# Last layer of a two-layer mixer kernel: the gates of the even and the odd token tile spread by a pair of matmuls on two row ranges

**Profiler page.** The page is one execution under the profiler, slowest core; times in us unless marked ns, Lnnn a source line. Parts: engine busy times, 40 slices in busy tenths (PEclk is TensorE's granted clock), DMA queues, the critical chain, the costliest instruction groups (busy, mean ns, idle before and its releaser), DMA issues.

```text
span 737.4 us, 10594 instructions
## 1 busy us (share of the span) xinstructions
PE 535.1 (73%) x3796; PEld 339.0 (46%) x3796; DVE 508.6 (69%) x1434; ACT 249.6 (34%) x611; POOL 227.0 (31%) x228
## 2 busy tenths in 40 slices
PE   2479888279679797997761408457818699999995
PEld 2345455158468696875551403344616333333331
DVE  5996855986699999866694397793484455656564
ACT  2543310231331313234421000335274465555541
POOL 4000000047888888877774110000061000000000
PEclk9675755558589898967875558757965799999999
DMA  7100000101201101121111130000000000000000
GB/s 207 28 1 0 1 13 1 45 19 26 40 21 21 21 21 21 21 37 28 33 23 6 26 63 1 0 1 0 1 0 1 1 0 1 16 0 15 1 15 15
DMA packets 24956, 14.61 MB, mean 20 GB/s; under 512 B 13805, under 2 KB 22212, under 8 KB 24644
## 3 DMA queue, kind: packets, MB, share of 16 engines
q1 hardware_dynamic: 20292, 12.40, 6.5%
q0 software_dynamic: 4608, 1.48, 2.7%
HBM read 12.16 MB, written 1.71 MB: 19 GB/s over the span
## 4 chain that ended last, share of the span: by engine, by line
PE 39%; POOL 27%; DVE 20%; issue 9%; ACT 3%; DMA 2%; SPq 0%; DVEq 0%; POOLq 0%
POOL gs L539 26%; PE PS L1183 8%; PE PS L1213 8%; PE PS L1192 3%; PE PS L1116 2%; PE PS L877 2%; PE PS L904 2%; PE PS L895 2%; PE PS L867 2%; PE PS L856 2%; DVE bst L1405 1%; PE PS L1173 1%; PE PS L966 1%; PE PS L1107 1%; DMA xq<-in_x_dram 1%
## 5 line engine op out<-in xcount | busy, mean ns | idle before, releaser
L539 POOL DMA_INDIRECT gs<-table_s_dram,idx x144 | 195.7, 1359 | 45.0 <-issue 43.6
L1885 DVE TENSOR_TENSOR big<-big,PS 128x512 f32<-128x512 f32 x88 | 56.3, 683 | 49.1 <-PE PS L1192 49.1
L1009 PE MATMUL PS<-big 128*128 128x128 fp8e4 x1024 | 68.8, 238 | 19.1 <-DVE big L1640 19.1
L1009 PEld LDWEIGHTS PS<-big 128*128 128x128 fp8e4 x1024 | 67.6, 108 | 20.9 <-DVE big L1640 20.9
L1183 PE MATMUL PS<-xq,keys 64*128 64x512 f32 x256 | 68.2, 649 | 6.0 <-ACT big L788 6.0
L788 ACT ACTIVATE big<-PS,cols 128x512 f32<-128x512 f32 x88 | 53.4, 688 | 51.3 <-PE PS L1183 51.2
L1640 DVE TENSOR_SCALAR big<-oute 128x256 int32<-128x256 int32 x256 | 59.3, 407 | 3.7 <-PE PS L1009 3.6
L992 PE MATMUL PS<-big,msg 128*120 128x276 bf16 (+49 forms) x218 | 35.5, 314 | 21.4 <-DVE big L1684 18.4
L529 POOL PARTITION_ALL_REDUCE gmax<-gmax x1 | 0.4, 391 | 147.2 <-DVE gmax L1558 147.2
L1213 PE MATMUL PS<-big,dst_all 128*64 128x512 f32 x176 | 42.6, 605 | 2.5 <-DVE big L1885 2.5
L1035 PE MATMUL PS<-w,xn 128*128 128x64 f32 x256 | 42.3, 318 | 0.0
(11 more groups left out here) (317 smaller groups left out, 987.0 us busy)
## 6 DMA issues: line engine op xcount, KB each, us to landing
hiT<-rows_dram SPq DMA_DIRECT2D x12, 256.0 KB, 3.3
gs<-table_s_dram,idx POOLq DMA_INDIRECT x144, 2.5
big<-in_L_ffn_edge_index_dram SPq DMA_DIRECT2D x1, 2048.0 KB, 11.2
big<-rows_dram SPq DMA_DIRECT2D x6, 256.0 KB
xq<-in_x_dram SPq DMA_DIRECT2D x2, 512.0 KB, 6.1
keys<-in_L_ffn_W_dram SPq DMA_DIRECT2D x2, 512.0 KB, 6.4
out_dram<-big SPq DMA_DIRECT2D x8, 128.0 KB, 2.4
dst_all<-in_L_ffn_W_dram SPq DMA_DIRECT2D x1, 512.0 KB, 8.0
```

Source lines behind the costliest of these rows:

```text
L539: nc.gpsimd.indirect_dma_start(gs[:, n % RB, j, :], None, table_s, bass.IndirectOffsetOnAxis(idx_s[:, c:c + 1], axis=0)).then_inc(sem(f"ro ...
L1009: ins = mm(count_acc, codes[:, 0, q, :], codes[:, 1, q, :], start=False, stop=False, skip_group_check=True)
L1885: V.tensor_tensor(h, h, PS[:, 3 + m % 2, :], ALU.mult).then_inc(sem("h1_gated"), 1)
```

**Starting point.**

| | us |
|---|---|
| median of 3 runs (lowest to highest) | 739.58 (739.26 to 739.73) |
| profiled execution, its own time | 739.24 |
| its span in the trace | 737.4 |
| busy: PE, DVE, ACT, POOL | 535.1, 508.6, 249.6, 227.0 |

**Computes.**

```python
def _L1_ffn_ref(x, Wg, bg, W1, b1, W2, b2):      # 8 experts, D = 64, H = 256
    xf = x.reshape(-1, D)
    top_w, top_i = jax.lax.top_k(xf @ Wg + bg, 2)
    top_w = jax.nn.softmax(top_w, axis=-1)
    w_dense = jnp.sum(jax.nn.one_hot(top_i, E) * top_w[..., None], axis=1)
    out = 0
    for e in range(E):
        h = jax.nn.gelu(xf @ W1[e] + b1[e], approximate=False)
        out = out + w_dense[:, e:e + 1] * (h @ W2[e] + b2[e])
```

**Change tried.** Three things are kept twice, in partitions 0 to 23 and in partitions 64 to 87: `pick` and `b2s` (SP copies the rows by two small DMAs, once POOL has made them, ahead of the loads of the experts' weights) and the turned gates. `turn_gates` now puts the even tile's gates in rows 0 to 23 and the odd tile's in rows 64 to 87, and ACT copies them by two copies of half the length. `spread(G)` issues both tiles' matmuls one behind the other, the even tile's on rows 0 to 23 and the odd tile's on rows 64 to 87, to the same two banks as before. It stands ahead of the four `second1` of the round before, behind the wait for all four multiplies. The bias parts use the row range of their tile too.

```diff
-        b2s = sb("b2s", [3 * NE1, 3, C], BF16)
+        b2s = sb("b2s", [C + 3 * NE1, 3, C], BF16)
...
-        gT = wide[0:3 * NE1, 6144:8192].bitcast(BF16)
+        gT = wide[0:C + 3 * NE1, 6144:7168].bitcast(BF16)
...
+        def gate_rows(h):
+            return slice(C * h, C * h + 3 * NE1)
+
+        def gates_turned(k, h):
+            return PS[gate_rows(h), 6, 0:P * QT // 4].bitcast(BF16)
...
         def gates_of(n):
-            return gT.rearrange("k (p i h j) -> k p h i j", p=4, i=4, h=2)[:, n // 2, n % 2, :, :]
+            return gT[gate_rows(n % 2), 512 * (n // 2):512 * (n // 2 + 1)]
...
+            sp.wait_ge(sem("weights_split"), 1)
+            for tile in (pick, b2s):
+                sp.dma_start(tile[gate_rows(1), :, :], tile[gate_rows(0), :, :]).then_inc(sem("spread_rows_in"), 16)
             sp.wait_ge(sem("sums_read"), 1)
...
                 act.wait_ge(sem("g_turned"), k + 1)
-                nc.scalar.copy(gT[:, 1024 * k:1024 * (k + 1)], gates_turned(k)).then_inc(sem("gT_made"), 1)
+                for h in range(2):
+                    ins = nc.scalar.copy(gT[gate_rows(h), 512 * k:512 * (k + 1)], gates_turned(k, h))
+                ins.then_inc(sem("gT_made"), 1)
...
-            def spread(g):
-                if g >= 2:
-                    pe.wait_ge(sem("h1_gated"), 4 * (g // 2) - 1 + g % 2)
-                n, k = tokens_chunk(4 * (g // 2) + g % 2)
-                pe.wait_ge(sem("gT_made"), n // 2 + 1)
-                mm(PS[:, 3 + g % 2, :], pick[:, k // NH1, :], gates_of(n), start=True, stop=True)\
-                    .then_inc(sem("g_spread"), 1)
+            def spread(G):
+                if G >= 1:
+                    pe.wait_ge(sem("h1_gated"), 4 * G)
+                for h in range(2):
+                    n, k = tokens_chunk(4 * G + h)
+                    pe.wait_ge(sem("gT_made"), n // 2 + 1)
+                    mm(PS[:, 3 + h, :], pick[gate_rows(h), k // NH1, :], gates_of(n), start=True, stop=True)\
+                        .then_inc(sem("g_spread"), 1)
...
-                        mm(PS[C * h:C * (h + 1), 5 + p % 2, :], b2s[:, j, :], gates_of(n),
+                        mm(PS[C * h:C * (h + 1), 5 + p % 2, :], b2s[gate_rows(h), j, :], gates_of(n),
...
-            for g in range(2):
-                spread(g)
+            spread(0)
             for G in range(M1 // 4):
                 if G % (NE1) == 0:
                     pair_bias(G // NE1)
-                if 2 * G + 2 < M1 // NH1:
-                    spread(2 * G + 2)
                 pe.wait_ge(sem("h1_gated"), 4 * G + 4)
+                if 4 * G + 4 < M1:
+                    spread(G + 1)
                 for m in range(4 * G, 4 * G + 4):
                     second1(m)
-                if 2 * G + 3 < M1 // NH1:
-                    spread(2 * G + 3)
```

More of the change, by code:

```diff
@@ L277, in metaformer @@
         bounds = msg[:, 0:4 * GC].bitcast(I32).rearrange("p (a c) -> p a c", a=2)
-        pick = msg[0:3 * NE1, 0:NE1 * P].rearrange("p (e n) -> p e n", e=NE1)
+        pick = msg[0:C + 3 * NE1, 0:NE1 * P].rearrange("p (e n) -> p e n", e=NE1)
         gparts = msg[:, NE1 * P:NE1 * P + NT * 3 * NE1].rearrange("p (t a e) -> p t a e", t=NT, a=3)
@@ L290, in hidden_bank @@
             return PS[:, (0, 1, 2, 7)[m % 4], :]
-        def gates_turned(k):
-            return PS[0:3 * NE1, 6, :].bitcast(BF16)
+        def gate_rows(h):
+            return slice(C * h, C * h + 3 * NE1)
+        def gates_turned(k, h):
+            return PS[gate_rows(h), 6, 0:P * QT // 4].bitcast(BF16)
         def gates_of(n):
-            return gT.rearrange("k (p i h j) -> k p h i j", p=4, i=4, h=2)[:, n // 2, n % 2, :, :]
+            return gT[gate_rows(n % 2), 512 * (n // 2):512 * (n // 2 + 1)]
         def queries(u):
@@ L508, in split_weights @@
                 n3 = 3 * NE1
-                split(b2x3[:, :], C, [b2s[:, k, :] for k in range(3)], rsc[0:n3, 0, 0:C], rsc[0:n3, 1, 0:C])
+                split(b2x3[:, :], C, [b2s[gate_rows(0), k, :] for k in range(3)], rsc[0:n3, 0, 0:C], rsc[0:n3, 1, 0:C])
                 nc.gpsimd.memset(rsc[:, 0, 0:1], 0.0).then_inc(sem("weights_split"), 1)
@@ L573, in _ @@
             pool.wait_ge(sem("sums_read"), 1)
-            nc.gpsimd.memset(pick[:, :, :], 0.0).then_inc(sem("pick_steps"), 1)
+            nc.gpsimd.memset(pick[gate_rows(0), :, :], 0.0).then_inc(sem("pick_steps"), 1)
             for k in range(3):
                 pool.wait_ge(sem("pick_steps"), k + 1)
-                nc.gpsimd.affine_select(out=pick[:, :, :], in_=pick[:, :, :], compare_op=ALU.not_equal, fill=1.0,
+                nc.gpsimd.affine_select(out=pick[gate_rows(0), :, :], in_=pick[gate_rows(0), :, :], compare_op=ALU.not_equal, fill=1.0,
                                         base=-NE1 * k, pattern=[[-1, NE1], [0, P]], channel_multiplier=1)\
@@ L1222, in turn_gates @@
                     pe.wait_ge(sem("gT_made"), k)
-                for i in range(8):
-                    ins = tr(gates_turned(k)[:, P * i:P * (i + 1)],
-                             gparts[:, 8 * k + i, :, :].rearrange("p a e -> p (a e)"), ident_b[:, :])
+                for i in range(QT):
+                    h = i % 2
+                    ins = tr(gates_turned(k, h)[:, P * (i // 2):P * (i // 2 + 1)],
+                             gparts[:, QT * k + i, :, :].rearrange("p a e -> p (a e)"), ident_b[:, :])
                 ins.then_inc(sem("g_turned"), 1)
             pe.wait_ge(sem("ident_b_made"), 1)
-            pe.wait_ge(sem("weights_split"), 1)
+            pe.wait_ge(sem("spread_rows_in"), 32)
             pe.wait_ge(sem("gates1"), 1)
             turn_gates(0)
-            for g in range(2):
-                spread(g)
+            spread(0)
             for G in range(M1 // 4):
```

**After the run.** The kernel now needs 1.3% less time.

The changed kernel takes 729.33 us (median of 6 runs, 726.73 to 732.94) against 739.42 for the kernel before on the same chips (6 runs, 736.62 to 740.26): ratio 0.987, 95% interval 0.9841 to 0.9899, so 1.3% faster. The forecast was 727.8, range 725.0 to 731.3. The profiled execution took 729.8, its span is 727.2.

What follows compares the result with a forecast made beforehand. TensorE's queue was taken to bound the kernel up to round 28, DVE the last three rounds. Start +0.5, rounds -8.5, last rounds -3.2, turning -0.6 sum to -11.8: 727.4 for the profiled execution, forecast 727.8, range 725.0 to 731.3.

Steps and rivals of the forecast that it cites:

- One spread slot of 0.31 per round goes: Steady rounds: the pair runs abreast, so a round falls from 4.42 to 4.11 us; -8.5 us over 28 rounds.
- The hand-over from second1 to hidden1 costs 0.10: Steady rounds: PE's new change of matmul shape costs 0.10 us like all others, within bounds of 0 and 0.35.
- the rival built on a dearer hand-over: Second1 straight to hidden1 costs 0.35 instead of 0.10, 29 times: +7.3 us, total 735.1; chance 0.08.
- DVE's loop of 3.03: From pair to pair through VectorE's four multiplies: 3.03 us, about 1.1 below the new round, so hidden there.
- the last rounds: Second1 of round 28 to that of round 31, bound by DVE: 9.85 us instead of 13.02, -3.2.
- Turning, -0.6: Three times eight gate transposes on PE run two abreast on two column ranges: -0.6 us, bounds 0 and -0.7.
- The start, +0.5: Before round 0's second1: ACT's two copies add 0.17 us, round 1's pair ahead of it 0.32; together +0.5.
- What is hidden: Bias parts, SP's two row copies and its wait cost nothing: some 14 us of delay against over 120 of cover.
- the rivals: Serial pair 734.0 (0.06), costly hand-over 735.1 (0.08), slower through DVE's loop 764.7 (0.03), no difference 739.6 (0.03).

Runs made afterwards that it cites:

- order_alone: Kernel before with only the new order: both spreads side by side ahead of second1, all gates on rows 0 to 23; 732.85 us, ratio 0.99.
- ranges_alone: The change with the old order put back: both row ranges kept, one spread ahead of second1 and one behind; 743.79 us, ratio 1.0057.
- busy_in_copy: The change plus five matmuls of zeros on TensorE while ScalarE copies the first turned gates; 726.95 us, ratio 0.984.
- kept_busy: The change plus matmuls of zeros on TensorE in three waits at the start (20, 5 and 3); 724.55 us, ratio 0.9775.
- even_items: The change plus zeros at the start, odd rows of the first turned gates copied by VectorE, last hidden1 spread in even numbers; 726.41 us, ratio 0.983.
- vector_loaded: The change plus two unread additions on VectorE ahead of the last multiply of every round; 738.48 us, ratio 0.9993.
- all_three: The change plus zeros at the start, odd rows of the first turned gates copied by VectorE, last hidden1 spread in threes; 726.0 us, ratio 0.9839.
- two_copies_before: Kernel before with ScalarE's copy of the turned gates cut into two halves of 512 elements, same 24 rows; 739.41 us, ratio 1.0043.
- before_kept_busy: Kernel before plus matmuls of zeros on TensorE at three places at the start (20, 5 and 3); 739.56 us, ratio 1.0023.

**Why the prediction was right, and where it was off.**

The stretches of the last layer in the kernels that the points below use, worked out as in the table above; the clock is that in `second1` of round 0:

| us | clock | to s 0 | s 0 to s 28 | s 28 to s 31 | to end | sum |
|---|---|---|---|---|---|---|
| before | 1.00 | 13.24 | 130.73 | 13.02 | 6.13 | 163.12 |
| order_alone | 1.00 | 13.79 | 127.90 | 9.87 | 6.19 | 157.75 |
| ranges_alone | 0.50 | 14.00 | 131.75 | 13.02 | 6.63 | 165.40 |
| after | 0.50 | 13.97 | 123.70 | 9.88 | 6.48 | 154.03 |
| busy_in_copy | 1.00 | 13.75 | 121.30 | 9.88 | 6.57 | 151.50 |
| kept_busy | 1.00 | 12.03 | 121.29 | 9.88 | 6.57 | 149.77 |
| even_items | 1.00 | 11.45 | 120.44 | 10.07 | 6.57 | 148.53 |

- *One spread slot of 0.31 per round goes.* Right. With the clock at 1.00 (busy_in_copy), s 0 to s 28 is 121.30 against 130.73: -9.43, of which the three turnings are 0.66, so 0.313 per round (0.305 forecast). In order_alone, on one row range, it is 0.10.
- *The hand-over from second1 to hidden1 costs 0.10.* Right: 1.87 from `second1` to `hidden1`, as to a spread before, so the rival built on a dearer hand-over did not come. The Trainium skill, "TensorEngine Tiling (Array Packing)", Key Properties, has a drain at a change of tiling mode. By the trace this change costs the 0.10 that the prediction worked out for the others.
- *DVE's loop of 3.03 is hidden under 4.11 and rules the last rounds.* Right: 3.07 at the end, -3.1 for the last rounds, and vector_loaded shows where it would have decided.
- *Turning, -0.6.* Right: 0.33 for 0.55, three times.
- *The start, +0.5.* Right where the clock stays (busy_in_copy: 13.75 against 13.24), but this is the step that failed in the change itself. I priced ACT's two copies at 0.17 of waiting (1.17 less 0.99 is 0.18; they took 1.15 against 1.00) and took for granted that PE's clock stays what it was in the profile before. The first spread came as forecast, 10.36 behind the exponentials against 10.22; but PE was also done with the turning 0.16 sooner, and so idled 1.40 instead of 1.09. Half clock followed in bias parts, the pair of round 1, `second1` and `hidden1`: 154.03 against 151.50 in the last layer, 2.5 us. The new order by itself does not do this: order_alone kept its clock.
- *What is hidden.* SP's wait and copies hide as I said: the experts' weights are loaded from 434.24, and `hidden1` starts at 565.11 without a wait. But from the last `second1` to the end the change takes 6.48 instead of 6.13, for which the prediction has no term. All kernels with SP's two added DMAs take as long (6.48 to 6.63; those without take 6.13 to 6.20 where the clock stays). The last output is issued 2.7 behind the last `second1` in both kernels, so the difference lies behind that; its cause was not tried.

Put together: -11.8 forecast, +2.5 for the clock and +0.35 at the end that I had not, is -8.95, and -9.1 was measured. That the time still fell into the range is in part luck: the range had no term for the clock, only room for a dearer hand-over and for no gain from turning, and neither came; and the medians are 10.1 apart, 1.0 more than the last layer gives in the profiles, which is well within what the stages ahead vary by. For the same reason the 0.2% that I took a measurement to tell was too little: the interval is 0.6% wide. None of the rivals came: the pair runs abreast, no hand-over is dear, and DVE is about 1.0 us a round from the bound.

**What to carry to other kernels.**

A matmul that uses few rows of the array held TensorE's queue as long as a full one here (a step of 0.22 for a spread of 24 rows; in busy_in_copy five matmuls of zeros on 128 rows took 1.25 and in all_three three took 0.82, so 0.215 each). Put two of them on different row ranges, one right behind the other and into different banks, and the second is all but free (0.39 for both here, 0.60 on the same rows). Keep work that comes in such pairs even: three items took 1.98 here, four 1.99. Try the order by itself before keeping data twice for two row ranges: it gave 5.4 us of the last layer here, against 9.1 for the whole change and 11.6 where that kept its clock (busy_in_copy). Where a loop's start holds waits of a microsecond or so, look at the granted clock in it before and after an edit: 0.3 us more of waiting went with 2.5 us lost here, and half of the copy on an idle engine, or a few matmuls of zeros, kept the clock at 1.00 there in all six profiles of such kernels.

**What was not expected of the hardware.**

An added wait of a fraction of a microsecond, from 1.09 and 1.12 to 1.40 and 1.43, went with half clock in the whole of round 0 (in the first profile of the change 0.64 on average from 585 to 586, 0.50 in the windows up to 592, 1.00 from 593). Yet waits of 1.45 and 2.04 in the last rounds left the clock at 1.00 in three kernels (before, ranges_alone, two_copies_before), while in before_kept_busy waits of 1.45 and 2.05 were followed by half clock (the last `second1` took 3.10 instead of 1.94); which of the two comes, the runs do not let one foretell. And from one execution to the next the last layer repeats to 0.1 us (154.03 and 154.0) while the start of it moves by 6.8 (573.17 and 580.0), so medians of whole runs hide effects of 2 us that the stretch of one profile shows.
